# A ViT tower on one core: the split, the gate, the dense experts and attention's split written as one pipeline, with padded expert slots and short first units at the end

## The chip, the cores and the metric

The kernel runs on one core of a Trainium2 chip, in one launch. The metric is the device time of the launch in microseconds (us). The engines are TensorE (PE; its weight loads are PEld), VectorE (DVE), ScalarE (ACT), GpSimd (POOL), and SyncE (SP), which here only issues DMAs.

## The reference, cut to what matters

```python
h = tok(x)                                  # unfold 3x3, two small products, a gate: 12544 tokens of 64
h = h + rwkv(layernorm(h))                  # a recurrence over the tokens
h = h + ffn0(layernorm(h))                  # 8 experts of width 128, all computed, the two best weighed
h = h + attn(layernorm(h))                  # f = l2norm(.), softmax(f f^T) f, blended 0.8/0.2, l2norm
h = h + ffn1(layernorm(h))                  # 8 experts of width 256, the best one only

# ffn0: probs = softmax(x @ gate_w + gate_b); cw = the two largest probabilities per token, else 0
#   acc += cw[:, e] * (gelu(x @ W1[e] + b1[e]) @ W2[e] + b2[e])
# ffn1: C = ceil(1.25 * T / E) = 1960; pos = place of the token in its expert's queue; pos < C is kept
#   buf[idx, pos] = x; y = relu(buf @ w1 + b1) @ w2 + b2; the token gets its row times its probability
```

## The kernel before

The 12544 tokens are 98 tiles of 128, in 14 groups (`NG`) of 7 tiles (`GRP`, 896 tokens, `QB`). The stages follow one another, each a block of its own: every engine finishes the block before the next begins. `outputs` ends the recurrence and stores `h_rwkv`. Then:

- `load_all("C")` and `moe1_weights` load two identities and the weights of the dense experts, and VectorE splits them into two f16 parts.
- `split_features("C0_")` reads `h_rwkv`, normalizes two groups at a time on VectorE with squares and roots on ScalarE, and writes each token as a high and a low f16 part. TensorE turns them (L1777) and ScalarE copies the turned tiles to `XT` (L1797).
- `experts_dense` walks over the groups. For group g+1 TensorE computes the eight experts' hidden products (`hidden`, L1262 and L1264, in four PSUM banks of `pH`), and ScalarE applies Gelu (L1337). Between them it makes group g's seven output tiles (`tile`, L1273, two banks of `pY`), which VectorE weighs (L1405) and sums over experts (L1407). The gate runs one pair of groups ahead, in 12 VectorE steps per group and one on GpSimd. The sum is stored as `h_experts`. All middle pairs are in hardware loops (`Fori`).
- `load_all("D")` loads constants; `split_features("D_")` reads `h_experts` back, normalizes as before and by length too, and fills `ftok` and `Fhl`.
- `attention` does 14 x 98 units. SP clears the experts' rows in DRAM during the second block of queries (L1866), from 98 partitions of zeros.
- `tail` walks over 7 units (`NP`) of 14 tiles: unit i is blended while unit i-1 is normalized and unit i-2 gated (L2152 to L2191). GpSimd then sends the unit's 14 tiles with one indirect DMA each to the slots of their experts (L2087), 98 in all.
- `experts_sparse` walks over 8 experts of 1960 slots, each as four units (`CU`) of 128, 128, 128 and 106 partitions with four slots in each (`PART`). SP loads a unit's rows (`load_x`, L1536, and `load_rest`, L1541) and the weights (`load_w`, L1528), TensorE turns and multiplies, VectorE finishes (L1667 to L1681), and GpSimd sends the four slots' rows to the output (L1640).

In these blocks each engine's instructions run in the order in which they are written. The names in the rows: `C_` is the dense experts (and the first split), `D_` attention (and the second), `F_` the tail, `E_` the sparse experts.

Of the kernel before, what the change touches and what calls it, by code (L numbers as in the profile page):

```python
# [11 lines left out]
D = CH  # L12
# [33 lines left out]
SR, ZR = 98, 5  # L46
# [742 lines left out]
def outputs(nc, w, h, hout, rkv, gate_, eye):  # L789

    with ExitStack() as ctx:
# [14 lines left out]
            "step", "squares", "affine", "root", "turned", "turned_copied", "projected", "summed"))  # L806
        hv, ov = chunk_rows(h), chunk_rows(hout)
# [6 lines left out]
        def _(sp):  # L814
# [8 lines left out]
            for k in range(2):  # L823
                load(k, k)
            for g in range(NG):
                sp.wait_ge(s_out, g + 3)
                if g + 2 < NG:
                    load(g + 2, g % 2)
                store(g, g % 2)
            for k in range(2):  # L830
                sp.wait_ge(s_st[k], 32 * (NG // 2) + 32)

# [42 lines left out]
        def _(pool):  # L875
            pool.sem_inc(s_gn, 2)
            with pool.Fori(0, NG // 2) as gg:
# [298 lines left out]
def moe_constants():  # L1176
# [6 lines left out]
         "dump": EX * CAP + tok,  # L1183
         "tok": tok,
         "empty": TOK + np.arange(EX * CAP)[:, None],
# [4 lines left out]

def experts_dense(nc, h, hout, XT, w, eye, top):

    with ExitStack() as ctx:
# [4 lines left out]
        cs = sb("cs", [128, 2, GRP, EX])  # L1200
        cT = sb("cT", [GRP * EX, 2, 128])
        pr = sb("pr", [128, 2, EX, D])
        acc = sb("acc", [128, GRP, D])
        hin = sb("hin", [128, 2, GRP, D])
        ho = sb("ho", [128, 2, GRP, D])
        pH = ps("pH", [128, 4, 512])
        pY = ps("pY", [128, 2, 512])
        pB = ps("pB", [128, 512])
        pC = ps("pC", [128, 512])
        pL = [pC[:, x:x + GRP * EX] for x in (128, 256)]  # L1210
        cw = sb("cw", [128, 2, GRP, EX])
        lg = sb("lg", [128, 2, GRP, EX])
        sg = sb("sg", [128, 2, 3, GRP])
        gt = sb("gt", [128, 2, GRP, EX, EX])
        eq = sb("eq", [128, 2, GRP, EX, EX])
        sel = sb("sel", [128, 2, GRP, EX])
        s_lg, s_e, s_tie, s_gate = (sem(x) for x in ("logits", "exp", "ties", "gate_step"))
        LINKS = 12
        LOGITS, SHIFTED, EQUAL = 0, 2, 6
        s_in = [sem(f"h_in{k}") for k in range(2)]  # L1220
        s_st = [sem(f"stored{k}") for k in range(2)]
        s_h, s_G, s_y, s_pr, s_red, s_cs, s_cT, s_cTs, s_b, s_acc, s_out = (sem(x) for x in (
            "hidden", "gelu", "products", "weighted", "summed", "weights_moved", "weights_turned", "weights_copied",
            "bias", "accumulated", "out"))
        hv = h.rearrange("(g p j) c -> g p j c", p=128, j=GRP)
        ov = hout.rearrange("(g p j) c -> g p j c", p=128, j=GRP)
        block = ctx.enter_context(nc.Block())

        @block.sync
        def _(sp):  # L1230
            for k in range(2):
                sp.dma_start(hin[:, k], hv[k]).then_inc(s_in[k], 16)
            with sp.Fori(0, NG // 2 - 1) as gg:
                for k in range(2):
                    sp.wait_ge(s_out, 2 * gg + k + 1)
                    sp.dma_start(hin[:, k], hv[2 * gg + 2 + k]).then_inc(s_in[k], 16)
                    sp.dma_start(ov[2 * gg + k], ho[:, k]).then_inc(s_st[k], 16)
            for k in range(2):
                sp.wait_ge(s_out, NG - 2 + k + 1)
                sp.dma_start(ov[NG - 2 + k], ho[:, k]).then_inc(s_st[k], 16)  # L1240
            for k in range(2):
                sp.wait_ge(s_st[k], 16 * (NG // 2) + 16)

        @block.gpsimd
        def _(pool):

            lower = w["less"][:, :].rearrange("p (a e f) -> p a e f", a=1, e=EX).broadcast_to([128, GRP, EX, EX])
            with pool.Fori(0, NG // 2) as q:
                for k in range(2):
                    pool.wait_ge(s_gate, q * (2 * LINKS) + done(EQUAL, k))  # L1250
                    pool.tensor_tensor(eq[:, k], eq[:, k], lower, ALU.mult).then_inc(s_tie, 1)

        @block.tensor
        def _(pe):
            pe.sem_inc(s_G, 4)
            pe.sem_inc(s_pr, 2)

            def hidden(g, k, e):
                for half in range(2):
                    u = g * (2 * EX) + 2 * e + half  # L1260
                    pe.wait_ge(s_G, u + 1)
                    pe.matmul(pH[:, (2 * e + half) % 4, 0:QH], w["W1"][:, 0, e, :], XT[:, bass.ds(g * QB + half * QH, QH)],  # L1262
                              start=True, stop=False)
                    pe.matmul(pH[:, (2 * e + half) % 4, 0:QH], w["W1"][:, 1, e, :], XT[:, bass.ds(g * QB + half * QH, QH)],  # L1264
                              start=False, stop=True).then_inc(s_h, 1)

            def tile(g, k, j):
                if j == 0:
                    pe.wait_ge(s_G, g * (2 * EX) + 2 * EX + 4)
                pe.wait_ge(s_pr, g * GRP + j + 1)  # L1270
                y = (k + j) % 2
# [1079 lines left out]
```

## Time and profile before

| what | us |
|---|---|
| median of 3 runs (4351.71 to 4372.21) | 4361.18 |
| the profiled execution's own time | 4367.63 |
| its span | 4365.8 |
| TensorE busy | 3852.9 (88%) |
| VectorE busy | 3170.2 (73%) |
| ScalarE busy | 2772.3 (64%) |
| GpSimd busy | 438.6 (10%) |

About 1.8 us of the profiled execution lie outside the span. Busy shares are means over stages with different limits, so the stretches below are read one by one. A busy time of TensorE includes matmuls in flight; of GpSimd's DMAs it is the time to issue them.

### The profile page before, as it was taken

How to read it: one execution, taken by the hardware profiler on the slowest of the kernel's cores; microseconds unless marked ns; L12 is line 12 of the kernel's file. 1: busy time of each engine (PE TensorE's matmuls, PEld its weight loads, DVE VectorE, ACT ScalarE, POOL GpSimd, SP SyncE). 2: the span in 40 equal slices, each digit the busy share in tenths (PEclk: the TensorE clock that was granted, in tenths of full speed). 3: DMA queues.
4: the chain of work that ended last, by engine and by line, in shares of the span. 5: the costliest groups of instructions: out<-in, count | busy, mean ns of one | idle time of the engine just before them, and what ended most of it. 6: DMA issues, size and time to landing. Idle time of an engine off the chain costs nothing. (4 is left out here: it accounts for less than half of the span.)

```text
span 4365.8 us, 77069 instructions
## 1 busy us (share of the span) xinstructions
PE 3852.9 (88%) x22709; PEld 2492.9 (57%) x22709; DVE 3170.2 (73%) x5697; ACT 2772.3 (64%) x5901; POOL 438.6 (10%) x527
## 2 busy tenths in 40 slices
PE   7995699999996399589999999999999999998274
PEld 4553588888885288445555555555555555556264
DVE  2233566666657687789899989998999899898354
ACT  2232554555452355378888888888888888884132
POOL 0000111111111000000000000000000000002767
PEclk9897799999995599789999999999999999996577
DMA  5421000000002200130010000000000000001142
GB/s 70 48 29 37 13 1 0 0 0 0 0 0 47 55 22 21 42 92 4 0 5 4 4 0 4 4 4 0 4 4 4 0 4 4 0 0 33 60 83 52
DMA packets 213988, 82.80 MB, mean 19 GB/s; under 512 B 193328, under 2 KB 207088, under 8 KB 213904
## 3 DMA queue, kind: packets, MB, share of 16 engines
q1 hardware_dynamic: 205136, 70.75, 8.4%
q0 software_dynamic: 8768, 11.00, 1.0%
q8 instruction: 44, 0.72, 0.1%
q14 instruction: 40, 0.33, 0.0%
HBM read 42.86 MB, written 32.39 MB: 17 GB/s over the span
## 5 line engine op out<-in xcount | busy, mean ns | idle before, releaser
L1941 DVE TENSOR_TENSOR D_El<-D_E,D_Eh 128x896 f16<-128x896 f32 x1372 | 1498.3, 1092 | 215.7 <-ACT D_E L1926 192.2
L1926 ACT ACTIVATE D_E<-D_pS 128x896 f32<-128x896 f32 x1372 | 1241.4, 916 | 0.0
L1925 ACT ACTIVATE D_Eh<-D_pS 128x896 f16<-128x896 f32 x686 | 629.0, 917 | 213.0 <-PE D_pO L1903 208.4
L1885 PE MATMUL D_pS<-D_qhi,Fhl 128*128 128x448 f16 x2744 | 744.3, 353 | 5.4 <-DMA D_qlo<-Fhl 5.4
L1903 PE MATMUL D_pO<-D_Eh,ftok 128*128 128x448 f16 x2744 | 743.2, 352 | 1.7 <-DVE D_El L1941 1.7
L1885 PE MATMUL D_pS<-D_qlo,Fhl 128*128 128x448 f16 x2744 | 744.0, 353 | 0.0
L1903 PE MATMUL D_pO<-D_El,ftok 128*128 128x448 f16 x2744 | 743.0, 352 | 0.0
L1939 DVE CAST D_Eh<-D_E 128x896 f16<-128x896 f32 x686 | 425.4, 620 | 0.0
L1885 PEld LDWEIGHTS D_pS<-D_qhi,Fhl 128*128 (+1 forms) x2744 | 268.6, 98 | 256.6 <-DMA D_qlo<-Fhl 5.6
L1903 PEld LDWEIGHTS D_pO<-D_Eh,ftok 128*128 (+1 forms) x2744 | 266.3, 98 | 258.7 <-DVE D_El L1941 8.6
L1885 PEld LDWEIGHTS D_pS<-D_qlo,Fhl 128*128 (+1 forms) x2744 | 268.8, 98 | 251.4 <-issue 1.3
L1903 PEld LDWEIGHTS D_pO<-D_El,ftok 128*128 (+1 forms) x2744 | 268.5, 98 | 250.6
L2087 POOL DMA_INDIRECT expert_rows<-F_rows,F_dest x98 | 102.4, 1045 | 2157.3 <-DVE F_dest L2191 2127.7
L1926 ACT ACTIVATION_READ_ACCUMULATOR D_E<-D_pS (+1 forms) x1372 | 286.4, 209 | 0.0
L1337 ACT ACTIVATE C_G<-C_pH,CW_b 128x448 f32<-128x448 f32 x224 | 129.3, 632 | 119.8 <-PE C_pH L1264 118.8
L479 PE MATMUL R_bX<-R_XX,R_Ys 128*128 128x128 f32 x980 | 186.6, 280 | 17.0 <-ACT R_Ys L594 17.0
L664 POOL TENSOR_TENSOR R_ML<-R_PM,K_lev 128x128 f32<-128x128 f32 x245 | 133.4, 575 | 669.8 <-DVE R_PM L732 669.8
L1273 PEld LDWEIGHTS C_pY<-CW_W,C_G 128*128 128x128 f32 x1568 | 189.0, 192 | 9.0 <-ACT C_G L1337 0.7
L1273 PE MATMUL C_pY<-CW_W,C_G 128*128 128x64 f32 x1568 | 185.9, 272 | 0.0
L470 PE MATMUL R_bX<-R_XX,R_ML 128*128 128x128 f32 x980 | 168.0, 294 | 0.8 <-DVE R_XX L738 0.6
L478 PE MATMUL R_bX<-R_Ys,R_XX 128*128 128x128 f32 x784 | 168.2, 296 | 0.5 <-ACT R_Ys L594 0.4
L1110 PE MATMUL A_po<-A_w,A_u 128*112 128x64 f32 (+1 forms) x1120 | 155.4, 285 | 7.9 <-DVE A_u L1158 7.9
(332 smaller groups left out, 5127.5 us busy)
## 6 DMA issues: line engine op xcount, KB each, us to landing
expert_rows<-D_zeros SPq DMA_DIRECT2D x32, 262.2 KB
A_xa<-in_x SPq DMA_DIRECT2D x8, 784.0 KB, 14.2
A_xb<-in_x SPq DMA_DIRECT2D x8, 784.0 KB, 14.0
C_hin<-h_rwkv SPq DMA_DIRECT2D x28, 224.0 KB, 2.5
E_rest<-expert_rows SPq DMA_DIRECT2D x24, 146.0 KB, 3.4
h_tokens<-A_hst SPq DMA_DIRECT2D x28, 112.0 KB, 2.0
B_hin<-h_tokens SPq DMA_DIRECT2D x28, 112.0 KB, 2.6
O_hin<-h_tokens SPq DMA_DIRECT2D x28, 112.0 KB, 2.7
```

Of the source, the lines that this page charges most:

```text
L470: pe.matmul(pY[t], ML[:, l - 1, t, :], XX[:, p, t, 0, :], start=True, stop=True).then_inc(s_Y, 1)
L478: pe.matmul(pX[t][:, 0, :], XX[:, p, t, 1, :], Ys[:, l - 1, t, :], start=True, stop=True)
L479: pe.matmul(pX[t][:, 1, :], Ys[:, l - 1, t, :], XX[:, p, t, 1, :], start=True, stop=True).then_inc(s_pX, 1)
L664: pool.tensor_tensor(tcols(ML[:, l - 1], l, 1), tcols(PM[:, p, :, 0:128], l, 1), tcols(lev, l, 1), ALU.mult).then_inc(s_ML, 1)
L1110: m = pe.matmul(po[0:SUB, g * CH:(g + 1) * CH], u[0:K, q, g * SUB:(g + 1) * SUB], w3[0:K, q, :], start=(q == 0), stop=(q == NCH - 1))
L1273: m = pe.matmul(pY[:, y, e * D:e * D + D], G[:, k, e, j * 128:j * 128 + 128], w["W2"][:, e, :], start=True, stop=True)
L1885: m = pe.matmul(pS[:, r % 3, half, 0:QH], keys, q[:, b % 2, half * QH:half * QH + QH], start=(q is qhi), stop=(q is qlo))
L1903: m = pe.matmul(pO[:, half, 0:QH], ftok[:, n, :], e[:, r % 3, half, :], start=first and x == 0, stop=last and x == 1)
L1925: act.activation(Eh[:, r % 3], pS[:, r % 3, :, 0:QH], ACT.Exp, scale=1.0 / (FS * FS))
L1926: act.activation(E[:, r % 3], pS[:, r % 3, :, 0:QH], ACT.Exp, scale=1.0 / (FS * FS), accum_out=den[:, bass.ds(b * U + n, 1)]).then_inc(s_E, 1)
L1939: dve.tensor_copy(Eh[:, r % 3], E[:, r % 3]).then_inc(s_hD, 1)
L1941: dve.tensor_tensor(El[:, r % 3], E[:, r % 3], Eh[:, r % 3], ALU.subtract).then_inc(s_lo, 1)
```

## The change

- `load_all`, `moe1_weights` and `split_features` are gone, and with them the arrays `h_experts` and `XT`. The dense experts' weights are loaded by SP at the start of `outputs`.
- `experts_dense` loads `h_rwkv` into `h_res`, which stays in SBUF. Its VectorE program now has, between weighing a tile and summing it, steps of three other chains: `S` (the first split, 9 steps, pair i+2), `L` (the gate, 17 steps on two groups at once, pair i+1, nothing on GpSimd) and `T` (attention's split, 12 steps, pair i-1). Their squares, roots, high parts and copies stand in ScalarE's program between the Gelus, the turns in TensorE's. No loop is left in it. `pH` has three banks. The products are written as before, expert by expert.
- `attention` clears the rows from 124 partitions, and loads the first two experts' sparse weights (POOL clears their empty halves).
- `tail` has eight units, of 1, 1 and six times 2 groups (7, 7, 14, ... tiles).
- `experts_sparse` has 1984 slots per expert; its last unit has 112 partitions. The first two experts' weights are there when it starts.

```diff
+US = 4
+LASTP = -(-(CAP - (CU - 1) * 128 * US) // (16 * US)) * 16
+CAPP = (CU - 1) * 128 * US + LASTP * US
-SR, ZR = 98, 5
+SR, ZR = 124, 4
...
@@ outputs, SP
             for k in range(2):
                 load(k, k)
+            moe1_load(sp, mw, eye1, eye16, ins, cst, s_mw, s_mz)
...
@@ experts_dense, TensorE
+            for k in range(2):
+                turn("experts", 0, k)
+            pe.wait_ge(s_w, 6)
+            hidden(0, 0)
+            logits(0)
+            for e in range(1, EX):
+                hidden(0, e)
+            for i in range(NP):
+                for k in range(2):
+                    g = 2 * i + k
+                    for e in range(EX):
+                        if g + 1 < NG: hidden(g + 1, e)
+                        if e < GRP: tile(g, e)
+                        if k == 0 and e in (1, 3) and i + 1 < NP: turn("experts", i + 1, e // 2)
+                        if e == 4: turn_weights(g)
+                        if k == 1 and e == 0 and i + 1 < NP: logits(i + 1)
+                        if k == 1 and e in (4, 6) and i >= 1: turn("attention", i - 1, (e - 4) // 2)
+                        if e == EX - 1: bias(g)
+            for k in range(2):
+                turn("attention", NP - 1, k)
@@ ScalarE
+                    for e in range(EX):
+                        if g + 1 < NG: gelu(g + 1, e)
+                        if k == 0:
+                            if e == 1 and A: squares("attention", i - 1)
+                            if e == 1 and B: move("experts", i + 1, 0)
+                            if e == 2 and C: squares("experts", i + 2)
+                            if e == 3 and B: move("experts", i + 1, 1)
+                            if e == 5 and A: root("attention", i - 1)
+                            if e == 5 and C: root("experts", i + 2)
+                        else:
+                            if e == 1 and A: high("attention", i - 1)
+                            if e == 2 and C: high("experts", i + 2)
+                            if e == 4 and B: exps(i + 1)
+                            if e in (5, 7) and A: move("attention", i - 1, (e - 5) // 2)
+                        if e == 5: weights_moved(g)
@@ VectorE (A, B, C: i >= 1, i + 1 < NP, i + 2 < NP)
+                        weigh(g, j)
+                        if t == 0:
+                            if A: T(i - 1, 1)
+                            if C: S(i + 2, 1)
+                            if A: T(i - 1, 2)
...
+                        elif t == 5:
+                            if A: T(i - 1, 7)
+                            if C: S(i + 2, 5)
+                            if C: S(i + 2, 6)
...
+                        total(g, j)
+                    finish(g)
+            for n in range(1, 13):
+                T(NP - 1, n)
@@ experts_sparse
-    PART = [128] * (CU - 1) + [(CAP - (CU - 1) * 128 * US) // US]
+    PART = [128] * (CU - 1) + [LASTP]
-            sp.wait_ge(s_z, 1)
             load_x(0)
-            load_w(0)
             load_x(1)
             load_rest(0)
-            load_w(1)
@@ attention, SP
+                if b == 6:
+                    sp.wait_ge(s_z, 3)
+                    for e in range(2):
+                        load_sparse_weights(sp, ins, w, s_w, e)
@@ tail
-    NP, W, RB = NG // 2, 2 * GRP, 4
+    GROUPS = [1, 1] + [2] * (NG // 2 - 1)
+    NP, W, RB = len(GROUPS), 2 * GRP, 4
```

**ScalarE, in the dense experts.** In the rows, `C_pH` is the hidden product, `C_G` its Gelu, `C_cT` the turned gate weights, `C_ss` and `C_su` the statistics of the two splits. Before, one step of two groups:

```order
L1326 ACT_TABLE_LOAD
L1326 ACTIVATE C_lg<-C_lg 128x56 [waits C_gate_step] x2
L1337 ACT_TABLE_LOAD
L1337 ACTIVATE C_G<-C_pH,CW_b 128x448 [waits C_hidden] x4
L1342 ACTIVATE C_cT<-C_pC 56x128 [waits C_weights_turned]
```

The same engine after the change, in the first group of a middle pair:

```order
L1398 ACTIVATE C_sq<-f_rows 128x896 [waits C_split_step]
L1392 ACTIVATE C_G<-C_pH,CW_b 128x448 [waits C_hidden] x2
L1421 ACTIVATE Fhl<-C_pT 128x896 [waits C_turned]
L1392 ACTIVATE C_G<-C_pH,CW_b 128x448 [waits C_hidden] x4
L1409 ACT_TABLE_LOAD
L1409 ACTIVATE C_su<-C_su 128x28 [waits C_unit_step]
L1406 ACTIVATE C_ss<-C_ss 128x14 [waits C_split_step]
L1431 ACTIVATE C_cT<-C_pC 56x128 [waits C_bias,C_weights_turned]
L1392 ACT_TABLE_LOAD
L1392 ACTIVATE C_G<-C_pH,CW_b 128x448 [waits C_hidden] x4
```

Gelus now queue behind instructions that wait for VectorE's chains, and two more table loads stand in each pair.

**VectorE, in the dense experts.** `C_pr` is a weighed tile, `C_acc` its sum. Before, in the loop over pairs:

```order
L1405 TENSOR_TENSOR C_pr<-C_pY,C_cs 128x512
L1406 REGISTER_ALU
L1407 TENSOR_REDUCE C_acc<-C_pr 128x64
L1381 REGISTER_ALU
L1362 SCALAR_TENSOR_TENSOR C_lg<-C_pC,CW_gb 128x56 x2
```

After the change, the first tiles of a middle pair:

```order
L1597 TENSOR_TENSOR C_pr<-C_pY,C_cw 128x512
L1517 TENSOR_REDUCE C_su<-h_res 128x14
L1489 TENSOR_REDUCE C_ss<-h_res 128x14
L1519 TENSOR_SCALAR C_su<-C_su 128x14
L1602 TENSOR_REDUCE C_acc<-C_pr 128x64
L1597 TENSOR_TENSOR C_pr<-C_pY,C_cw 128x512
L1521 TENSOR_TENSOR f_rows<-h_res,C_su 128x896
L1491 TENSOR_SCALAR C_ss<-C_ss 128x14
L1602 TENSOR_REDUCE C_acc<-C_pr 128x64
```

Steps over 896 elements per partition that belonged to the two splits have moved between the tiles.

## Rows read from the trace of the kernel before

**Rows 1.** The page: the span.

```profile
span 4365.8 us, 77069 instructions
```

**Rows 2.** Stretches: us; PE, PEld, DVE, ACT, POOL busy; clock, DMA share, GB/s.

```profile
1432.00:1508.60 76.60, 11.70 (x98) 9.87 (x98) 55.53 (x146) 23.21 (x44) 0.46 (x1) 0.50 0.19 55
1508.60:1523.00 14.40, 12.41 (x93) 5.54 (x93) 8.57 (x26) 13.17 (x22) 2.91 (x2) 0.64 0.10 33
1523.00:1799.20 276.20, 274.06 (x2182) 228.62 (x2178) 223.27 (x380) 140.36 (x246) 15.27 (x12) 1.00 0.07 21
1799.20:1879.40 80.20, 15.68 (x98) 10.22 (x98) 60.18 (x198) 25.58 (x58) 0.00 (x0) 0.50 0.17 48
3968.80:4150.20 181.40, 82.27 (x371) 78.21 (x371) 99.42 (x228) 29.90 (x43) 102.40 (x98) 0.50 0.19 56
4150.20:4365.80 215.60, 135.87 (x832) 124.57 (x832) 105.70 (x386) 60.89 (x129) 145.93 (x128) 0.77 0.35 68
```

**Rows 3.** Groups from 1523 to 1799.2: busy us, mean ns | idle.

```profile
L1337 ACT ACTIVATE C_G<-C_pH,CW_b 128x448 f32<-128x448 f32 x208 | 120.7, 632 | 119.5 <-PE C_pH L1264 118.8
L1407 DVE TENSOR_REDUCE C_acc<-C_pr 128x64 f32<-128x512 f32 x98 | 101.8, 1039 | 3.4
L1405 DVE TENSOR_TENSOR C_pr<-C_pY,C_cs 128x512 f32<-128x512 f32 x98 | 67.5, 689 | 50.8 <-PE C_pY L1273 50.7
```

**Rows 4.** Timeline (start, us, engine, line): TensorE, first split and dense experts.

```profile
1458.46 1.67 PE L1777 MATMUL C_pT<-eye16c,C_tk 128*128 128x128 f16 x14 [30.32 <-DVE C_tk L1765]
1562.44 0.86 PE L1282 MATMUL C_pC<-CW_gate,XT 128*128 128x8 f16 x28
1602.78 0.84 PE L1282 MATMUL C_pC<-CW_gate,XT 128*128 128x8 f16 x28
```

**Rows 5.** Timeline: a wide VectorE step, a small one, two of ScalarE.

```profile
3977.67 1.08 DVE L2106 TENSOR_REDUCE F_sa<-F_sq 128x14 f32<-128x896 f32 x1 [1.08 <-ACT F_sq L2062]
3998.50 0.27 DVE L2158 SCALAR_TENSOR_TENSOR F_rank<-F_rows,c_prio 128x112 f32<-128x112 f32 x1
3976.62 0.95 ACT L2062 ACTIVATE F_sq<-F_fc 128x896 f32<-128x896 f32 x1 [6.57 <-DVE F_fc L2103]
3968.77 1.28 ACT L2058 ACT_TABLE_LOAD   x1 [0.37 <-PEq L1815]
```

**Rows 6.** Timeline, SP: the clearing of the experts' rows.

```profile
1884.44 23.39 SPq L1866 DMA_DIRECT2D expert_rows<-D_zeros  x32
```

**Rows 7.** Stretch: the second half of the clearing (columns of Rows 2).

```profile
1900.00:1920.00 20.00, 20.00 (x108) 10.34 (x106) 18.02 (x21) 17.99 (x33) 0.00 (x0) 1.00 0.84 258
```

**Rows 8.** Timeline, tail: two units ready; fifteenth send.

```profile
4007.17 0.17 DVE L2191 TENSOR_TENSOR F_dest<-F_sf,F_drop 128x14 uint32<-128x14 f32 x1
4021.36 0.17 DVE L2191 TENSOR_TENSOR F_dest<-F_sf,F_drop 128x14 uint32<-128x14 f32 x1
4028.28 0.96 POOL L2087 DMA_INDIRECT expert_rows<-F_rows,F_dest  x1 [0.30 <-DVE F_top L2161]
```

**Rows 9.** Timeline, TensorE at the start of the sparse experts.

```profile
4154.17 0.69 PE L1565 MATMUL E_pT<-eye,E_xin 128*128 128x128 f32 x2 [66.00 <-DMA E_xin<-expert_rows]
4158.81 3.62 PE L1577 MATMUL E_pH<-E_xT,E_w 128*128 128x256 f32 x8
```

**Rows 10.** Timeline, GpSimd, sparse experts: a send of 128 partitions, one of 106.

```profile
4172.65 0.96 POOL L1640 DMA_INDIRECT out<-E_res,E_tok  x1 [32.44 <-DVE E_res L1681]
4188.05 1.56 POOL L1640 DMA_INDIRECT out<-E_res,E_tok  x1 [0.30 <-DVE E_y L1670]
```

**Rows 11.** Timeline, TensorE, sparse experts: sixteen products, twice.

```profile
4201.61 1.89 PE L1588 MATMUL E_pY<-E_w,E_hid 128*128 128x64 f32 x16
4209.53 0.69 PE L1565 MATMUL E_pT<-eye,E_xin 128*128 128x128 f32 x2 [2.36 <-DMA E_xin<-expert_rows]
4212.84 3.51 PE L1588 MATMUL E_pY<-E_w,E_hid 128*128 128x64 f32 x16
```

**Rows 12.** Stretch: after that pause (columns of Rows 2).

```profile
4210.00:4213.00 3.00, 3.00 (x12) 2.87 (x10) 0.67 (x4) 1.00 (x2) 2.53 (x2) 0.50 0.61 122
```

More of the change, by code:

```diff
@@ L1211, in experts_dense @@
[L1211 to L1221, printed above, removed]
@@ L1233, in _ @@
[L1233 to L1242, printed above, removed]
+            for g in range(NG):
+                if g >= 4:
+                    sp.wait_ge(s_split, split((g - 4) // 2, 1))
+                sp.dma_start(h[:, group(g), :], hv[g]).then_inc(s_in[g % 4], 16)
@@ L1244, in _ @@
+            tail_load(sp, tw, tc, tins, cst, s_tail, s_tz)
         @block.gpsimd
         def _(pool):
[L1247 to L1251, printed above, removed]
+            pool.memset(tw["gate"][:, :], 0.0).then_inc(s_tz, 1)
@@ L1253, in _, with turn @@
         @block.tensor
         def _(pe):
-            pe.sem_inc(s_G, 4)
-            pe.sem_inc(s_pr, 2)
-            def hidden(g, k, e):
+            def turn(stage, q, k):
+                n = place[stage, q, k]
+                if stage == "experts":
+                    pe.wait_ge(s_split, split(q, 9))
+                else:
+                    pe.wait_ge(s_unit, unit(q, 12))
+                if n >= 1:
+                    pe.wait_ge(s_moved, n)
+                for j in range(GRP):
+                    m = pe.transpose(pT[:, j * 128:j * 128 + 128], ftok[:, (2 * q + k) * GRP + j, :], eye16[:, :])
+                m.then_inc(s_turn, 1)
@@ L1259, in hidden @@
+            def hidden(g, e):
+                if e == 0:
+                    pe.wait_ge(s_moved, place["experts", g // 2, g % 2] + 1)
                 for half in range(2):
                     u = g * (2 * EX) + 2 * e + half
[L1261 to L1265, printed above, removed]
@@ L1301, in step @@
-            def step(g, k, q=None, ahead=True, out=True):
-                for e in range(EX):
-                    if ahead: hidden(g + 1, 1 - k, e)
-                    if q is not None and e == 0: logits(q)
-                    if out and e < GRP: tile(g, k, e)
-                    if out and e == GRP - 3: turn_weights(g, k, q)
-                    if out and e == EX - 1: bias(g, k)
-            step(-1, 1, q=0, out=False)
-            step(0, 0, q=1)
-            step(1, 1)
-            with pe.Fori(1, (NG - 2) // 2) as m:
-                step(2 * m, 0, q=m + 1)
-                step(2 * m + 1, 1)
@@ L1316, in _ @@
-            step(NG - 2, 0)
-            step(NG - 1, 1, ahead=False)
+                pe.wait_ge(s_moved, place["experts", q, 1] + 1)
+                if q >= 1:
+                    pe.wait_ge(s_cTs, 2 * q - 1)
+                for j in range(W):
+                    for x in range(2):
+                        m = pe.matmul(pC[:, 128 + j * EX:128 + j * EX + EX], Fhl[:, (q * W + j) * 128:(q * W + j) * 128 + 128], w["gate"][:, x, :],
+                                      start=(x == 0), stop=(x == 1))
@@ L1504, in experts_sparse @@
         pY = ps("pY", [128, 2, 512])
-        s_w = [sem(f"weights_in{k}") for k in range(2)]
         s_x = [sem(f"rows_in{k}") for k in range(XB)]
```

892 lines of the change are left out of this document (484 added, 408 removed).

## The prediction

> **What bounds the kernel now.** Read first the span, 4365.8 us [rows 1], then busy time by stretch, because the busy shares of the page mix stages with other limits. The reader is to see three kinds of stretch [rows 2]. From 1432 to 1508.6 and from 1799.2 to 1879.4 (loads, then a split of all tokens) TensorE works 11.7 of 76.6 us and 15.7 of 80.2 us at a granted clock of 0.50: 157 us in which VectorE's chain is what ends last. Between them, 276.2 us of dense experts have TensorE busy for 274.1 us at the full clock, while VectorE works 223.3 and ScalarE 140.4. Last, the tail and the sparse experts: TensorE works 82.3 of 181.4 us and 135.9 of 215.6 there, while GpSimd issues sends for 102.4 and 145.9 us, and its sends turn out below to follow one another. Next, the groups of the dense stretch [rows 3]: a tile costs VectorE 0.69 us to weigh and 1.04 to sum, and ScalarE waits 118.8 us for TensorE, so two engines have room. The gate's products come once per pair of groups, at 1562.44 and 1602.78, so a pair takes 40.3 us of TensorE [rows 4].
>
> The sum is made against the profiled execution, 4367.6 us, of which 1.8 lie outside the span; it stands 6.5 above the median of 4361.2.
>
> **The start.** The loads and the first split end, and the first product of the output tiles starts at 1523.0, 91 us after 1432 [rows 2]. After the change the weights are loaded under `outputs`: 17 DMAs, about 9 us of SP's time, of a stage of over 90 us in which SP loads and stores with pauses; I cost them at nothing, and at 9 us if that cover is gone. What is left ahead of the first output tile is one chain. I price a VectorE step over 896 elements at 1.08 us, a small one at 0.17 to 0.27, a wide ScalarE step at 0.95 and a table load at 1.28 [rows 5], a turn of 7 tiles at half of 1.67 [rows 4]. First rows landed 2.5; S steps 1 to 3, 2.4; splitting the weights, 2.9; S steps 4 to 9 with root and high part, 5.4; two turns and two copies in series, as there is one turn buffer, 3.9; one hidden product and the logits, 2.5, then L1 to L3, 1.1. Then the root of pair 1 waits behind VectorE's interleaved steps, 2.4, and one table load, 1.3. Last, 16 Gelus at 0.58 apart and a high part, 9.8. This is 34.2 us, so the first tile is at about 1466.4: **-56.6 us**.
>
> **The pipeline.** Per middle pair VectorE now has: 14 tiles at 1.65 (a step that does not depend on the one before starts a little before its end), 23.1; four steps to finish two groups, 2.6; five wide steps each of S and T, 10.2; their eleven small ones, 1.8 to 2.0; 17 steps of L at 0.30, 5.1. That is 43 us. TensorE has the 40.3 it had and four turns. At the low clock two turns took 1.67 [rows 4]; at the full one I take half, so 1.7 for four: 42.0. Both engines are full, in a pair that has two product buffers between them. Nothing gives a wait there for free. Queued behind ScalarE's waits for VectorE are the Gelus, and behind these TensorE's hidden products, now with three banks. The worst place is the roots (the sixth expert of the first group): sqrt may be loaded while ScalarE waits, but the two roots, the copy of the gate weights, the load of Gelu's table and a Gelu follow VectorE's step with 2.5 to 3 us, and VectorE's light tiles just there leave it about 2 us without a product. At the squares I find about 1 us more. So 46 us per middle pair (four of them); 42.5 for the first, without T; 43 for the sixth, without S; 39 for the last, which took 34.3. The sum is 308.5 against 276.2: **+32.3 us**. Bounds: 43 per middle pair, where VectorE alone counts (-12), and 52, where every wait of ScalarE adds fully (+24).
>
> **The end of it.** From the last addition at 1799.2 to attention's first load there are 80.2 us [rows 2]. Now only T of the last pair is left, 12 steps with squares, root and high part, 9.3, then two turns and copies, 4.1, and 0.3 for the block's end: 13.7. **-66.5 us**. Attention itself keeps its code for TensorE, ScalarE and VectorE: 0.
>
> **Clearing the rows.** The 32 stores leave from 124 partitions in place of 98. SP issues them in 23.4 us [rows 6], and the DMA engines show a mean share of 0.84 while they run, at 258 GB/s [rows 7]: 32 stores of 262 KB, some 35 us. The next queries that stand behind them in SP's queue are needed two blocks of queries, some 297 us, after attention's start. So I cost the change at nothing between 35 us and 290 us of clearing; beyond that each us of delay is lost once. A share of 0.84 is close to 14 of 16 engines. By the Trainium skill ("DMA: Bandwidth & Descriptors", section "Why a DMA increments its semaphore by 16 and not by 1") a DMA runs on the largest number of engines up to 16 that divides its outermost size: 14 for 98, and the trace agrees; but 4 for 124, which would stretch the clearing to about 125 us, an estimate from that page, and the sum would still be the same.
>
> **The tail.** One send takes 0.96 to 1.6 us and 0.30 between, 98 of them 102.4 us of issue [rows 2]. GpSimd's fifteenth starts at 4028.28 while the second unit has been ready since 4021.36 [rows 8], so it never waits again. After the change units 0 and 1 are half as wide and the first send comes some 10 us sooner (near 3998), but GpSimd then runs dry twice. What counts is when the first full unit, the third, is ready: half-wide rounds of 4.9 and 5.8 us, three rounds of about 13, 13.5 and 14.2 (the last is the distance of the two units, 4007.17 to 4021.36, in [rows 8]), from 3972.7: 4024.2, so 84 sends start near 4025 and not at 4028.28. **-3 us**, between -6 and +2.
>
> **The sparse experts.** TensorE turned the first rows at 4154.17 but had to wait for weights until 4158.81 [rows 9]. The weights are now there: hidden products 4.4 us sooner, and later rows, which stood behind ten weight DMAs on SP, 0.9 less. **-5 us** (-3 to -6). From the first send, 4172.65, GpSimd never idles above 0.30 us between two [rows 10]. A send from 128 partitions takes 0.96, one from 106 takes 1.56 [rows 10] and up to 1.8, and there are 32 of the latter. In sum 145.9 us [rows 2]: with 96 sends at 0.98 the 32 take 1.62 each. For 112 partitions there is no row. Bounds: 1.62, no gain, and 0.96, as 128 take. I take 0.96, since the 106 cost more than the 128, so it is not the amount but the number that is awkward: 32 x 0.65 = **-20.7 us**. By the same rule of the Trainium skill 106 has only 2 as a divisor and 112 has 16; by it the sum is the same, -20.7. VectorE finishes a unit in 3.7 us against GpSimd's 5.1, so the sends stay the bound.
>
> Sum: -56.6 + 32.3 - 66.5 - 3 - 5 - 20.7 = -119.5 us, so 4248 on the profiled execution and 4242 from the median. I predict **4246 us**.
>
> **Rivals.** (1) The coupling is dearer: each wait of ScalarE on VectorE and each pause of TensorE adds, 55 us per middle pair and 5 more for two of the others, +46: about 4290. For it speaks that both engines are at 42 to 43 of 46 us; against it that VectorE's steps were spread over the tiles where TensorE is busy. 14 in 100. (2) The clock falls for part of each pair. After a pause of 2.36 us sixteen products took 3.51 us in place of 1.89 [rows 11], at a granted clock of 0.50 [rows 12]. One such spell of some 8 us per pair costs 4 to 5 us, +35: about 4280. 12 in 100. (3) Sends from 112 partitions cost as those from 106: 4266. 12 in 100. (4) No coupling loss at all, 43 per pair, and a shorter start: about 4230. 12 in 100. (5) Slower than before: TensorE, now paced by VectorE, is held at 1.2 GHz throughout. A pair's 42 us of products would become about 80, +34 each over 46, 238 in all: 4484. It decides once more than three of the seven pairs run so. Against it: the dense stretch has 1.00 with TensorE 99% busy [rows 2], and 91% would remain. 2 in 100. (6) The change does not do what it says, because the new block's end or the unrolled code eats the gain: about 4330. 3 in 100. The forecast itself: 45 in 100.
>
> **How the numbers follow.** The likeliest case's own range is 4232 to 4262. The range for 8 in 10 takes in no loss by coupling below and rivals 1 to 3 in part above: 4224 to 4286. About 0.5% is what a measurement of this kernel can tell from no change, 22 us; only rival 5 and a little of 6 reach it: faster 0.97, same 0.01, slower 0.02.
>
> **What would show each step.** The first product tile near 35 us after `outputs`; distances of the gate's products near 46 us with TensorE busy above 90% and the clock at 1.00; attention's first load near 1789; the fifteenth send about 3 us sooner against attention's end; no wait for weights at the sparse start; sends from 112 partitions at 0.96. Pairs of 50 us or more, a clock under 0.9 in the dense stretch, or sends of 1.5 us for 112 partitions would each prove a step wrong.

## The result, and the profile after

The changed kernel takes 4244.03 us (median of 4 runs, 4240.77 to 4247.55) against 4364.1 us of the kernel before (4351.71 to 4372.21): a ratio of 0.9728, with a 95% interval of 0.9706 to 0.975. The prediction was 4246 us, with a range of 4224 to 4286. The profiled execution took 4240.87 us; its page begins with its span, 126.9 us below that of [rows 1]:

```profile
span 4238.9 us, 74998 instructions
```

The stretches of the changed kernel, with the columns of [rows 2]: from the new stage's start to its first output tile, from there to the last addition, from there to attention's first load, the tail's sends, and the sparse experts from their first send on.

```profile
1430.70:1465.34 34.64, 14.31 (x79) 5.86 (x79) 18.72 (x41) 20.34 (x30) 0.12 (x1) 0.61 0.18 53
1465.34:1775.36 310.02, 293.72 (x2373) 243.72 (x2372) 259.66 (x443) 196.40 (x311) 0.00 (x0) 0.97 0.02 7
1775.36:1789.20 13.84, 1.83 (x14) 1.33 (x14) 6.80 (x13) 5.24 (x6) 0.00 (x0) 0.50 0.00 1
...
3879.20:4044.70 165.50, 83.97 (x378) 78.84 (x378) 102.67 (x260) 31.09 (x51) 99.18 (x98) 0.51 0.21 61
...
4069.80:4238.90 169.10, 118.12 (x772) 111.29 (x770) 98.60 (x370) 53.24 (x115) 125.24 (x128) 0.83 0.33 77
```

The instructions that bound these stretches (start, duration, engine, line), from the timeline of the changed kernel: first output tile, last addition, attention's first load, the tail's start, its fifteenth and last send, and the first send of the sparse experts.

```profile
1465.34 2.00 PE L1333 MATMUL C_pY<-CW_W,C_G 128*128 128x64 f32 x16
...
1774.73 0.63 DVE L1609 TENSOR_TENSOR h_res<-h_res,C_acc 128x448 f32<-128x448 f32 x1
...
1789.20 1.14 SPq L1974 DMA_DIRECT2D D_qhi<-Fhl  x2
...
3879.19 1.28 ACT L2167 ACT_TABLE_LOAD   x1 [0.37 <-PEq L1905]
...
3934.41 0.96 POOL L2201 DMA_INDIRECT expert_rows<-F_rows,F_dest  x1 [5.80 <-DVE F_dest L2310]
...
4044.66 0.96 POOL L2201 DMA_INDIRECT expert_rows<-F_rows,F_dest  x1 [0.30 <-issue]
...
4069.81 0.96 POOL L1849 DMA_INDIRECT out<-E_res,E_tok  x1 [24.20 <-DVE E_res L1887]
```

And the sends of the sparse experts as one line of statistics (durations in ns: least, median, most; first and last start), first of the kernel before ([rows 10] shows two of these sends), then of the changed one:

```profile
L1640 POOL DMA_INDIRECT out<-E_res,E_tok x128: 954/961/1795, 4172.7 to 4355.7; - x128
L1849 POOL DMA_INDIRECT out<-E_res,E_tok x128: 928/958/1195, 4069.8 to 4232.8; - x128
```

Set beside the same events of the kernel before, the terms of the prediction's sum come out so. All are differences in us, after minus before; the tail is counted from ScalarE's table load to the start of its last send (3968.77 and 4139.25 before), the sparse start from there to the first send (4172.65), the sends from first to last start (4355.74).

| term | predicted | measured |
|---|---|---|
| start: first output tile | -56.6 | 1465.34 - 1523.0 = -57.7 |
| pipeline, first tile to last addition | +32.3 | 310.0 - 276.2 = +33.8 |
| end, to attention's first load | -66.5 | 13.8 - 80.2 = -66.4 |
| attention, first load to the tail | 0 | 2089.99 - 2089.37 = +0.6 |
| tail | -3 | 165.5 - 170.5 = -5.0 |
| start of the sparse experts | -5 | 25.2 - 33.4 = -8.2 |
| sends of the sparse experts | -20.7 | 163.0 - 183.1 = -20.1 |
| behind the start of the last send | none | 6.1 - 10.1 = -4.0 |
| sum | -119.5 | -127.0 |

The terms of the sum came out near what it gave them, with two exceptions: the start of the sparse experts gained 8.2 us, outside the 3 to 6 stated for it, and 4.0 us came from a place that had no term. The sum missed by 7.5 us between the two profiled executions: it gave 4248 for the changed one, which took 4240.87. That the median lies within 2 us of the forecast is in part luck, since the medians differ by 120.1 us where the profiled executions differ by 126.8.

What the table does not show is whether a middle pair of 46 us was made of what the prediction named. The stretches of pairs 2 to 6 (from addition to addition), and the six microseconds behind one pause, in the columns of [rows 2]:

```profile
1508.60:1553.24 44.64, 41.90 (x354) 34.64 (x353) 39.78 (x70) 30.96 (x49) 0.00 (x0) 1.00 0.04 12
1553.24:1599.57 46.33, 43.60 (x354) 35.92 (x353) 39.72 (x70) 31.07 (x49) 0.00 (x0) 0.96 0.07 18
1599.57:1647.58 48.01, 45.27 (x355) 37.42 (x354) 39.74 (x71) 31.07 (x49) 0.00 (x0) 0.93 0.01 1
1647.58:1695.49 47.91, 45.17 (x355) 37.33 (x353) 39.75 (x70) 31.07 (x49) 0.00 (x0) 0.93 0.00 1
1695.49:1738.58 43.09, 41.56 (x350) 34.31 (x350) 35.16 (x61) 28.72 (x46) 0.00 (x0) 1.00 0.01 1
1656.00:1662.00 6.00, 5.97 (x29) 5.05 (x30) 2.95 (x5) 3.34 (x6) 0.00 (x0) 0.50 0.00 0
```

TensorE is busy 41.90 us in the first of them: that is what it has to do in a pair at full clock, and the prediction's 42.0. VectorE is busy 39.8 us, not 43: its steps' durations sum to 43.8 us there, but they overlap. The pair that is lengthened by nothing else than pauses takes 44.64; the others are longer with a lower mean clock, and what they add, up to 3.4 us, is busy time of TensorE. The pauses stand on TensorE's timeline, with ScalarE's wait that makes the first of them and the products behind it:

```profile
1516.96 0.36 PE L1323 MATMUL C_pH<-Fhl,CW_W 128*128 128x448 f16 x1 [2.02 <-ACT C_G L1392]
...
1653.70 0.95 ACT L1401 ACTIVATE C_sq<-f_rows 128x896 f32<-128x896 f32 x1 [3.86 <-DVE f_rows L1521]
...
1656.03 0.55 PE L1323 MATMUL C_pH<-Fhl,CW_W 128*128 128x448 f16 x1 [2.02 <-ACT C_G L1392]
1656.38 0.58 PE L1324 MATMUL C_pH<-Fhl,CW_W 128*128 128x448 f16 x1
1656.75 3.52 PE L1333 MATMUL C_pY<-CW_W,C_G 128*128 128x64 f32 x16
...
1670.90 0.36 PE L1323 MATMUL C_pH<-Fhl,CW_W 128*128 128x448 f16 x1 [0.71 <-ACT C_G L1392]
```

ScalarE waits 3.86 us for VectorE's third step of attention's split, the Gelus stand behind that wait, and TensorE waits 2.02 us for a Gelu. At the roots TensorE waits 0.71. After the same pause a product took 0.36 us in one pair (1516.96) and 0.55 in another (1656.03), and sixteen products 3.52 in place of 1.89 ([rows 11] had nearly the same two numbers). A pair is then 41.9 + 2.0 + 0.7 = 44.6, plus what the clock takes: 0 to 3.4 us in this execution.

### The profile page after: what moved, and what is told of

It reads as the page before. It is cut to its first block and busy times, and to the rows that moved or that the text cites. A ratio compares the mean times of both kernels' runs of the same rounds, so it can differ in the third digit from the quotient of the medians.

```text
span 4238.9 us, 74998 instructions
## 1 busy us (share of the span) xinstructions
PE 3843.4 (91%) x22716; PEld 2487.1 (59%) x22716; DVE 3107.3 (73%) x5474; ACT 2789.2 (66%) x5888; POOL 398.4 (9%) x516
## 6 DMA issues: line engine op xcount, KB each, us to landing
A_xa<-in_x SPq DMA_DIRECT2D x8, 784.0 KB, 14.7
```

## The experiments

The theory (A) after this reading: a pair is TensorE's own time, its pauses, and what the clock loses behind them; the pause at the squares is the one that counts. The rival (B) is the prediction's own wording: VectorE is full too, and the coupling as such makes the pairs long. Parts of the kernel that all versions share vary by themselves: the first output tile came at 1457.3 to 1466.2 us, so stages are compared from their own start. From the first tile to attention's first scores the changed kernel took 1793.31 - 1465.34 = 328.0 us. In six profiled executions with this same pipeline (the changed kernel twice, and four of the versions below that change something else) that stretch took 327.9 to 333.1 us, so the gains below, which are against 328.0, are at the low end.

**Squares one expert later.**

```diff
-                            if e == 1 and A: squares("attention", i - 1)
                             if e == 1 and B: move("experts", i + 1, 0)
-                            if e == 2 and C: squares("experts", i + 2)
+                            if e == 2 and A: squares("attention", i - 1)
+                            if e == 3 and C: squares("experts", i + 2)
```

> The changed kernel with ScalarE's two squares of each pair one expert later (attention's after the third Gelu in place of the second, the first split's after the fourth). In the changed kernel ScalarE waits 3.86 us for VectorE's third step of attention's split at that place, and TensorE then pauses 2.02 us; pairs take 44.6, 46.3, 48.0 and 47.9 us. Theory A: a pair is TensorE's own 41.9 us plus its pauses plus what the clock loses after them. Then the pause of 2.02 goes, the low clock behind it too, and the four pairs take about 42.6 each (the 0.7 us at the roots stays): about 16 us over the four, 1 to 2 over the two short ones, 4223 us for the profiled execution. Theory B: VectorE is full (the prediction's 43 us of work), so the pause appears at another place: pairs stay at 44.6 or more and the gain is under 9 us.

Measured: 4221.95 us, ratio 0.9683 (0.9657 to 0.9709). The four middle pairs took 42.84, 42.93, 42.95 and 42.93 us; from the first tile to attention 310.3 us, 17.7 less. The waits of three engines within 160 us of middle pairs (total us, times, longest), the rows that belong to the argument, first of the changed kernel, then of this one:

```profile
ACT C_sq L1401 <- DVE f_rows L1521: 15.4, 4, 3.9
PE C_pH L1323 <- ACT C_G L1392: 10.2, 7, 2.0
```

```profile
PE C_pH L1323 <- ACT C_G L1392: 4.5, 4, 1.1
...
ACT C_su L1409 <- DVE C_su L1530: 3.5, 4, 0.9
...
ACT C_sq L1401 <- DVE f_rows L1521: 2.2, 4, 0.6
```

The same 160 us as a stretch, in the columns of [rows 2]:

```profile
1510.00:1670.00 160.00, 155.47 (x1318) 129.78 (x1317) 146.52 (x262) 117.20 (x186) 0.00 (x0) 1.00 0.03 6
```

The wait at the squares went from 3.9 to 0.6 us, one pause per pair was left (at the roots, 1.1), and the clock was 1.00 throughout. That is theory A; the 42.6 expected missed the 0.4 that the roots' pause grew.

**The pause filled.** In `hidden`, with `pC`'s unused columns:

```diff
                 for half in range(2):
+                    if half == 1 and e == 3 and g % 2 == 1 and 1 <= g // 2 <= NP - 3:
+                        for _ in range(18):
+                            pe.matmul(pC[:, 240:496], w["W1"][:, 0, 0, :], w["W1"][:, 0, 0:2, :].rearrange("p a b -> p (a b)"), start=True, stop=True)
```

> The changed kernel with 18 products that nobody reads (256 columns each, f16) on TensorE in the middle of the fourth expert's hidden products of the first group, in pairs 2 to 5, where it stands still for 2.02 us. ScalarE's wait for VectorE stays. Theory A (the clock falls behind the pause, and that costs up to 3.4 us per pair): with TensorE at work there the clock stays at 1.00 and all four pairs take 44.6 to 45.0 us, so 46.3, 48.0 and 47.9 fall and 44.6 stays: about 8 us less in all. Theory B (the coupling of the engines makes the long pairs, the clock is incidental): pairs keep 44.6, 46.3, 48.0, 47.9.

Measured: 4227.68 us in its one run; pairs of 44.63, 44.72, 44.72 and 44.72 us, from the first tile to attention 319.9, 8.1 less. The middle pairs as a stretch, and ScalarE's wait, as long as before:

```profile
1510.00:1670.00 160.00, 156.89 (x1329) 130.24 (x1327) 140.72 (x247) 111.97 (x178) 0.00 (x0) 1.00 0.02 6
```

```profile
ACT C_sq L1404 <- DVE f_rows L1524: 15.4, 4, 3.9
```

Nothing of the coupling was changed, and work that is thrown away made this stage shorter: what the pairs of 46.3 to 48.0 had above 44.6 was the clock. Four short pairs in a row are hardly chance: of the 24 middle pairs in the six executions without the filler, three were that short, never two in one execution. With the first experiment, the 17.7 us divide into 8.1 for the clock and the rest for standing still.

**Half of each sum left out.** On the version with the squares later:

```diff
-                dve.tensor_reduce(acc[:, j, :], pr[:, t % 2].rearrange("p (e c) -> p c e", e=EX), AX.X, ALU.add).then_inc(s_red, 1)
+                dve.tensor_reduce(acc[:, j, :], pr[:, t % 2].rearrange("p (e c) -> p c e", e=EX)[:, :, 0:EX // 2], AX.X, ALU.add).then_inc(s_red, 1)
```

> The kernel with the squares one expert later (e1), where VectorE in addition sums only the first four experts of each weighed tile: the sum's other half is left out. That takes about 0.5 us from each of 14 sums per pair, 7 of VectorE's 39 to 40 us. Theory A (TensorE and its pauses set the pair): it stays at 42.9, or falls by at most 0.6 where VectorE reaches the inputs of the roots sooner. Theory B (VectorE sets it, as the prediction's 43 us would have it): it falls to 41.5 or less.

Measured: 4215.58 us in its one run; pairs of 42.5 us, 0.4 less, and TensorE's pause at the roots 0.71 in place of 1.13. VectorE's load fell as expected:

```profile
1510.00:1670.00 160.00, 157.15 (x1333) 131.01 (x1332) 126.70 (x265) 117.50 (x186) 0.00 (x0) 1.00 0.03 6
```

20 us less of VectorE's work than in the same stretch of the version it stands on (146.52) bought under half a microsecond per pair, all of it at one wait. VectorE's load does not set the pair here: theory B falls.

**The inputs of the roots one tile earlier.** On the version with the squares later:

```diff
                         elif t == 4:
                             if A: T(i - 1, 5)
                             if C: S(i + 2, 4)
                             if A: T(i - 1, 6)
+                            if C: S(i + 2, 5)
+                            if A: T(i - 1, 7)
+                            if C: S(i + 2, 6)
                         elif t == 5:
-                            if A: T(i - 1, 7)
-                            if C: S(i + 2, 5)
-                            if C: S(i + 2, 6)
+                            pass
```

> The kernel with the squares one expert later (e1), and VectorE's last three small steps ahead of the roots moved from the sixth tile to the fifth. In e1 ScalarE waits 0.88 us for them between the load of the table and the roots, and TensorE then pauses 1.13 us, the only pause left in a pair of 42.93. Theory A: the wait goes and TensorE's pause shrinks to 0.5 us or less, a pair takes 42.1 to 42.4 us, 3 us less than e1 in all. Rival: the pause is made by the two table loads and the three Gelus behind them alone (ScalarE is busy 4 us in a row), so the pair stays within 0.2 of 42.93.

Measured: 4211.9 us, ratio 0.9656 (0.964 to 0.9673), the lowest of all. Pairs take 41.74 to 41.83 us, from the first tile to attention 304.2, 6.1 less than with the squares alone and 23.7 less than the changed kernel's profiled execution (28.8 less than the slowest of the six). TensorE does not wait any more:

```profile
1510.00:1670.00 160.00, 159.89 (x1344) 132.45 (x1341) 150.87 (x271) 119.17 (x189) 0.00 (x0) 1.00 0.02 6
```

The whole pause of 1.13 went, not only ScalarE's wait of 0.88; more than theory A had expected. 41.8 is the floor: TensorE's own products.

**Attention's split taken out of the pipeline.** The calls with A in the three programs are gone; behind the last addition stand

```diff
-            for n in range(1, 13):
-                T(NP - 1, n)
+            for q in range(NP):
+                for n in range(1, 13):
+                    T(q, n)
```

and the same loop over ScalarE's and TensorE's steps.

> The changed kernel with attention's split taken out of the pipeline: all seven pairs are split one after the other behind the last addition; the first split and the gate stay between the tiles. Theory A (attention's split is what makes the pauses): middle pairs without it take TensorE's own time less two turns, 41 to 42 us, in place of 44.6 to 48.0, and the clock stays at 1.00; behind the last addition stand seven chains of 9 to 10 us and two turns, about 71 us in place of 13.8. In sum about 30 to 37 us slower than the changed kernel. Theory B (VectorE's load as such, or any chain between the tiles, makes the pairs long): they stay above 43.5, and the kernel is over 45 us slower.

Measured: pairs of 41.85 us, a clock of 1.00, a pause of 0.63 at the roots; from the first tile to attention 369.2 us, 41.2 more than the changed kernel, 4277.97 in its one run. The pairs are theory A's. The seven chains took 79.6 us and not the 71 expected: from the last addition, 1745.9, to the first scores at 1829.6 are 83.7 us, of which 4.1 lie behind the first load. So between the tiles attention's split costs 3 to 6 us per pair in the changed kernel, nothing in the version with both moves, and by itself 11.4.

**Sizes of the last unit and of the clearing.** Three kernels: the changed one with 1960 slots again, the kernel before with 1984 slots alone (and its rows cleared from 124 partitions, which 1984 slots need in place of 98), and the changed one with the rows cleared from 128 partitions.

```diff
-LASTP = -(-(CAP - (CU - 1) * 128 * US) // (16 * US)) * 16
-SR, ZR = 124, 4
+LASTP = (CAP - (CU - 1) * 128 * US) // US
+SR, ZR = 98, 5
```

> The changed kernel with 1960 slots per expert again: last unit of 106 partitions, clearing from 98. The prediction's theory (sends from 106 partitions cost 1.62 us, from 112 as from 128): 32 sends cost 0.65 more each, 20.7 us between the first and the last send, and what lies behind the last send grows from 5.1 to 8.5 us, together about 24 us: 4265 for the profiled execution. The clearing again at a DMA share near 0.84 for some 35 us in place of 0.27 for 85, with no effect on attention's time. Rival (the sparse experts gained by something else, the earlier weights or the dense part): under 15 us more.

```diff
+CAPP = 1984
...
-SR, ZR = 98, 5
+SR, ZR = 124, 4
...
-    PART = [128] * (CU - 1) + [(CAP - (CU - 1) * 128 * US) // US]
+    PART = [128] * (CU - 1) + [(CAPP - (CU - 1) * 128 * US) // US]
...
```

> The kernel before with the padded slots alone: 1984 slots per expert, last unit of 112 partitions, clearing from 124. By the prediction's term 20.7 us less between first and last send, and about 3 us less behind the last one, as the undoing in the changed kernel gave (20.0 and 3.1): 4344 for the profiled execution, ratio 0.9945 to the kernel before. If padding pays only together with the early weights or the pipeline, under 10 us.

```diff
-SR, ZR = 124, 4
+SR, ZR = 128, 4
```

> The changed kernel with the experts' rows cleared from 128 partitions, 31 stores, in place of 124 and 32. In the changed kernel the DMA share while clearing is 0.27 for some 85 us, against 0.84 for 35 us before. If the number of partitions decides on how many DMA engines a store runs (124 has 4 as its largest divisor up to 16, 128 has 16), the share goes above 0.9 and the clearing is over within 35 us; if the lower share came from something else in the new kernel (weights, queue order), it stays near 0.27. In either case attention's length, 2085.9 us from its first scores to the tail's start, stays within 1 us: nobody waits for the clearing.

Measured: undone, 4265.82 us (ratio 0.9781, 0.9758 to 0.9804), with 182.4 us from the first to the last send in place of 163.0 and 9.7 behind it in place of 6.1: 23.0 us more. Added alone, 4339.14 us (ratio 0.9939, 0.992 to 0.9957), with 162.8 in place of 183.1 and 6.2 in place of 10.1: 24.1 us less. Both ways the term holds, and it does not depend on the rest of the change. The sends of the two kernels:

```profile
L1849 POOL DMA_INDIRECT out<-E_res,E_tok x128: 954/961/1807, 4071.4 to 4253.8; - x128
```

```profile
L1641 POOL DMA_INDIRECT out<-E_res,E_tok x128: 931/958/1201, 4167.3 to 4330.2; - x128
```

The clearing, as stretches of the kernel with 124, 98 and 128 partitions:

```profile
1795.00:1875.00 80.00, 80.00 (x413) 40.85 (x412) 69.90 (x78) 71.22 (x131) 0.00 (x0) 0.97 0.27 94
```

```profile
1800.00:1820.00 20.00, 20.00 (x105) 10.25 (x104) 17.60 (x20) 17.57 (x32) 0.00 (x0) 0.98 0.88 260
```

```profile
1800.00:1820.00 20.00, 20.00 (x107) 10.28 (x106) 17.34 (x20) 17.54 (x33) 0.00 (x0) 1.00 1.02 364
```

At 124 partitions the DMA engines moved 94 GB/s and SP took 82.6 us to issue the stores; at 128, 364 GB/s, and all were issued in 21. The version with 128 took 4243.03 us in its one run, as long as the changed kernel. Attention's length did not feel it: 2085.9 us from its first scores to the tail with 124, 2085.8 with 98 and with 128.

**Even units in the tail.**

```diff
-    GROUPS = [1, 1] + [2] * (NG // 2 - 1)
+    GROUPS = [2] * (NG // 2)
```

> The changed kernel with the tail in seven units of two groups as before. The prediction's theory: the fifteenth send is 55.2 us behind the tail's start in the changed kernel and was 59.5 before, so it moves 4.3 us later and the last send with it, 4 to 6 us in all: about 4246. Rival (GpSimd's dry spells of 2.9 and 5.8 us eat the gain of the short units): last send within 1 us of where it is.

Measured: the fifteenth send 57.9 us behind the tail's start, the last one 169.0, in place of 55.2 and 165.5 (4244.79 us in its one run). By this the short units are worth 3.5 us of the 5.0. But even units did not start the tail as they had before. The first products of the tail, in this version and in the kernel before:

```profile
3879.04 9.56 PE L2124 MATMUL F_pt<-fold,OT 128*128 128x64 f32 x84 [0.99 <-PEq L1905]
```

```profile
3968.80 17.39 PE L2020 MATMUL F_pt<-fold,OT 128*128 128x64 f32 x84 [0.99 <-PEq L1815]
```

The same 84 products, after the same pause, took 17.39 us before, and VectorE waited 1.66 us for the first of them; here they took 9.56, and it did not wait. So the remaining 1.5 us of the 5.0 is the clock of these even units. With short units the clock does not matter: in the version with the squares later, which has them, the first products ran at the low clock too, 56 of them in 11.56 us:

```profile
3855.14 11.56 PE L2124 MATMUL F_pt<-fold,OT 128*128 128x64 f32 x56 [0.99 <-PEq L1905]
```

Its tail still took 55.2 and 165.5 us to the same two sends. The short units therefore give 5.0 us where even ones would start at the low clock, as in the profiled execution of the kernel before, and 3.5 where even ones start at the full clock.

**The sparse weights loaded late.** In attention's SP program

```diff
-                if b == 6:
-                    sp.wait_ge(s_z, 3)
-                    for e in range(2):
-                        load_sparse_weights(sp, ins, w, s_w, e)
```

and the two calls back at the start of `experts_sparse`, after `load_x(0)` and after `load_rest(0)`.

> The changed kernel with the sparse weights of the first two experts loaded at the start of the sparse experts again, in the old order on SP's queue. Between the tail's last send and the first send of the sparse experts lie 25.1 us in the changed kernel and 33.4 before, both from start to start. The prediction had 5 us for the early weights. If they account for the whole difference, it goes back to 32 or 33 us; by the prediction's term alone to 30; under 27 if the weights' place is worth nothing.

Measured: 29.5 us from the last send of the tail to the first of the sparse experts, in place of 25.2: the weights are worth 4.4. (The one run took 4237.45 us, less than the changed kernel, since its first output tile happened to come 8 us sooner.) The first hidden products stood at 4054.76, 4.70 behind the first turned rows, as in [rows 9] (4.64). Most of the other 3.9 us up to the 33.4 of before is two things. SP's first load came 1.3 us after the stage's start in the kernel before, where it waited until VectorE had cleared the weights' empty halves, and at once here. And the second unit's hidden products took 3.62 us before and 1.89 here. First the kernel before, then this version:

```profile
4150.21 1.28 ACT L1603 ACT_TABLE_LOAD   x1 [67.93 <-PEq L1958]
...
4151.52 0.58 SPq L1536 DMA_DIRECT2D E_xin<-expert_rows  x1
...
4163.82 3.62 PE L1577 MATMUL E_pH<-E_xT,E_w 128*128 128x256 f32 x8
```

```profile
4047.38 0.59 SPq L1748 DMA_DIRECT2D E_xin<-expert_rows  x1
4047.38 1.28 ACT L1814 ACT_TABLE_LOAD   x1 [66.59 <-PEq L2058]
...
4059.09 1.89 PE L1788 MATMUL E_pH<-E_xT,E_w 128*128 128x256 f32 x8
```

Only the first of the two is an effect of the change. The kernel before with padded slots starts the sparse experts by the same code as the kernel before, and there the second unit's products took 1.89 us as well, and the distance was 31.1 us:

```profile
4160.36 1.89 PE L1578 MATMUL E_pH<-E_xT,E_w 128*128 128x256 f32 x8
```

So some 2.3 us of the 8.2 belong to the low clock in one execution of the kernel before.

**The last pair by groups.** On the version with both moves, with the clearing from 128 partitions:

```diff
+        LG = NP - 1
+        ucols = lambda q: cols(q) if q < LG else group(2 * LG + q - LG)
...
+                        if i == LG:
+                            for n in {9: (1, 2), 10: (3,), 11: (4, 5, 6, 7), 12: (8, 9, 10, 11), 13: (12,)}.get(t, ()):
+                                T(LG, n)
                         total(g, j)
                     finish(g)
             for n in range(1, 13):
-                T(NP - 1, n)
+                T(LG + 1, n)
...
```

> The kernel with both moves of steps (e9), clearing from 128 partitions, and attention's split of the last pair done per group: the first group's between the last pair's tiles, where VectorE's and ScalarE's lists are empty, the second's alone behind the last addition. There the wide steps of VectorE are half as long (five of 1.09 become 0.6), ScalarE's two of 0.95 become 0.58, and one turn and copy of 2.0 us goes: 13.8 us become 8 to 9, 5 us less than e9, 4207 as the median. Rival: the steps between the last tiles hold VectorE up as much as they save behind them, since each tile there is already at VectorE's 1.65 us: gain under 2 us.

Measured: 4217.49 us, ratio 0.9664 (0.9648 to 0.9681), not below that without it (0.9656). Behind the last addition 8.6 us are left,

```profile
1756.20:1764.80 8.60, 0.93 (x7) 0.67 (x7) 4.37 (x12) 2.28 (x4) 0.00 (x0) 0.50 0.00 0
```

5.2 less, as expected; but the last pair itself takes 38.4 us in place of 34.8. From the first tile to attention that leaves 1.5 us. The rival: there each tile is at VectorE's pace, so a step put between two of them is paid in full. In the last group VectorE was busy 18.3 of 19.3 us here, and 14.7 of 15.7 without these steps.

**The changed kernel once more.**

> The changed kernel once more, for its ratio on the chip of the last kernels and for how much its pairs vary: four middle pairs between 44.6 and 48.0 us, which of them are long may differ; ratio to the kernel before 0.973.

Measured: 4242.35 us, ratio 0.9725 (0.97 to 0.975). Its middle pairs took 47.90, 48.00, 48.00 and 48.00 us, so all four had the low clock. In the other kernels with this pipeline unchanged the pairs lay between 44.6 and 49.5, so the clock cost up to 4.8 us in a pair.

## Why the prediction was right, point by point, and where it was not

- **The start** (-56.6, measured -57.7): from the stage's start to the first output tile the chain took 34.6 us where rows of the same shapes had given 34.2, and the stage began 1.3 us sooner, so SP's loads in `outputs` cost nothing. (1432 + 34.2 is 1466.2, not the 1466.4 of the text.)
- **The pipeline** (+32.3, measured +33.8): the size was right, the make-up in part wrong. TensorE's 42.0 us per pair was right (41.9). The step that failed is "Both engines are full": VectorE's 43 us allowed for too little of the overlap of its steps; it was busy 39.8, and taking 5 us of work per pair from it changed 0.4. The second is "The worst place is the roots": they cost 0.7 us and the squares 2.0, where the prediction had about 2 and 1. The third is rival 2, the fall of the clock: it was no alternative to the forecast but part of it, 0 to 3.4 us per pair here and up to 4.8 in another execution, where the forecast put nothing. The four pairs' mean, 46.7, is 44.6 plus 2.1 for the clock; the forecast had 46 from other parts. That these came to nearly the same is luck, and so is part of the 33.8: the changed kernel's second profiled execution had four pairs of 48.
- **The end** (-66.5, measured -66.4) and **attention** (0, measured +0.6) held.
- **The clearing** (0): no effect, while the stores took 82.6 us to issue in place of 23.4. By the Trainium skill ("DMA: Bandwidth & Descriptors", section "Why a DMA increments its semaphore by 16 and not by 1") 98, 124 and 128 partitions run on 14, 4 and 16 engines; the traces agree, with shares of 0.84 to 0.88, 0.27 and 1.02. The estimate of 125 us from that page was too long: 8.5 MB at the 94 GB/s shown take about 90 us. No run separates the reasons.
- **The tail** (-3, measured -5.0): the fifteenth send moved by 4.3 us, where the term had put it at 4025 against 4028.28, and the last send by 5.0. It was mis-sized by 2 us, within its bounds. The kernel before lost 1.66 us to a wait for products at the low clock, and half-wide first units do not feel that; with even units at the full clock the gain would have been 3.5.
- **The sparse start** (-5, measured -8.2): the weights gave 4.4. The term lacked SP's wait for VectorE's clearing (1.3 us). The rest is mostly the clock in the one profiled execution of the kernel before, some 2.3 us, and no merit of the change.
- **The sends** (-20.7, measured -20.1): the choice of 0.96 for 112 partitions was right: no send of the changed kernel took over 1.20 us. The term holds with the change undone and with it added alone.
- **Behind the last send** (no term, measured -4.0): the last transfers of 106 partitions land later than those of 112, and the last send itself is 0.6 us shorter. The prediction costed the issue and had no term for what is exposed behind the last one.

Rivals 1 and 4 (pairs of 55 and of 43 us) are out by pairs of 46.7 us on average, rival 3 by sends of 0.93 us from 112 partitions, rival 5 by a clock of 0.97 in the stage, and rival 6 by 13.8 us at the block's end.

## What to carry to other kernels

When chains of small steps are woven into a stage that TensorE fills, look for the instruction of another engine that waits for a chain while TensorE's inputs are queued behind it, and move that instruction until its input is ready: two such moves of a few lines gave 23.7 us here (up to 28.8, by the execution compared with), and brought the middle pairs to TensorE's own time. A pause of TensorE can cost more than its length, as the clock may fall behind it, so the mean clock of a stretch tells as much as the idle time. For an indirect or a strided DMA, try the neighbouring round numbers of partitions, and look at what is exposed behind the last one as well.

## What the runs showed of the hardware that was not expected

- The same pause of 2.02 us was followed by the full clock in some pairs (0.36 us per product) and by 1.2 GHz in others (0.55 to 0.58), at once or after a few products, within one execution and between executions of the same code. A pair then cost up to 3.4 us more in the changed kernel's profile, and up to 4.8 in others. Filling the pause with 18 products kept the clock at 1.00 in all pairs. Behind the pauses of 1.13 us of the version with the squares later (four pairs) the clock stayed at 1.00.
- The 84 products at the tail's start took 17.39 us in one kernel and 9.56 in another, after the same pause of 0.99 us.
- A store of 265 KB from 124 partitions runs at 94 GB/s, one of 262 or 274 KB from 98 or 128 at 260 and 364, and SP takes 2.8 us to issue it, in place of about 0.7.
- An indirect send from 112 partitions takes 0.93 us to issue, less than one from 128 (0.96), and one from 106 takes 1.55.
